# Attention over the pixels of 16 images: the scores as seven products of half blocks, with the steps of an image in turn

## The diff under test

The scores of an image are cut into 2x2 blocks: rows into query halves, the summed channels into channel halves, columns into key halves. Seven products of sums and differences of halves replace eight (168 matmuls of 512 columns for 192). The sums of the left side are made from U on VectorE, those of the right side from the normalised x, and both are split into parts. Products add in PSUM onto copied partial results: ScalarE copies the bank of `E12` to SBUF between its products, VectorE adds the copies to the other blocks. The loop now runs one image at a time: U, scores, V, O. Normalised x, U, P, V have one buffer each (`up` holds the left operands and then P, `tv` the right operands and then V), and all eight banks are used by each step. The scaling of a softmax tile goes to GpSimd, with the column sums of an image. Statistics go by 32x32 transposes on VectorE, not by small matmuls. `blocks_out` still has one buffer; `prob` and `blocks_in` have two.

```diff
...
+        up_hi = sb("up_hi", [P, 2, NT * HN], F32R)
+        up_lo = sb("up_lo", [P, 2, NT * HN], F32R)
+        x_in = sb("x_in", [P, KC, N])
+        prob = sb("prob", [P, 2, N])
+        blocks_in = sb("blocks_in", [P, 2, N])
+        blocks_out = sb("blocks_out", [P, N])
...
+        s1_buf = sb("s1_buf", [P, HN])
+        s125_buf = sb("s125_buf", [P, HN])
...
+            def spill(b, n):
+                sp.wait_ge(s_blocks, NT * b + n + 1)
+                blocks = blocks_out[:].rearrange("p (r t a) -> p r t a", r=NQ, t=NT)
+                for q in range(NQ):
+                    sp.dma_start(scratch[tile_of(n), :, :, q, :].rearrange("r b e -> b r e"),
+                                 blocks[q * Q:(q + 1) * Q, :, :, :].rearrange("b r t a -> b r (t a)")
+                                 ).then_inc(s_spill, 16)
+            def fetch(b, n):
+                sp.wait_ge(s_spill, 16 * NQ * (NT * b + n + 1))
+                if n >= 2:
+                    sp.wait_ge(s_ptlo, NT * b + n - 1)
+                sp.dma_start(blocks_in[:, n % 2, :],
+                             scratch[tile_of(n)].rearrange("r b q e -> (r b) (q e)")).then_inc(s_fetch, 16)
...
+            def normalise(b, n):
+                pool.wait_ge(s_inv, NT * b + n + 1)
+                pool.sem_inc(s_pool_met, 1)
+                nc.gpsimd.tensor_scalar(prob[:, n % 2, :], prob[:, n % 2, :], row_inv[:, n % 2:n % 2 + 1], None,
+                                        ALU.mult).then_inc(s_p, 1)
...
-            def average(waited, s, n, at, index):
-                pe.wait_ge(waited, s + 1)
-                pe.wait_ge(s_free, at - BANKS + 1)
-                nc.tensor.matmul(bank(index)[:, 0:2 * n], avg[:], mom[:, 0:2 * n], start=True, stop=True).then_inc(s_acc, 1)
-            def scores(b, p, t, u_turns=None):
-                if t == 0 and not (isinstance(b, int) and b == 0):
-                    pe.wait_ge(s_colout, b + 2)
-                if not (isinstance(b, int) and b == 0 and t < 2):
-                    pe.wait_ge(s_exp, NT * b + t - 1)
-                tile = slice(t % TH * P, (t % TH + 1) * P)
-                for k in range(KC):
-                    if u_turns:
-                        pe.wait_ge(s_free, u_turns[k] + 1)
-                    for left, right, start, stop in ((u_hi, xn_hi[p], k == 0, False), (u_hi, xn_lo[p], False, False),
-                                                     (u_lo, xn_hi[p], False, k == KC - 1)):
-                        for jh in range(2):
-                            pix = slice(jh * HN, (jh + 1) * HN)
-                            last = nc.tensor.matmul(ps_e[:, t % 2, pix], left[:, k, tile], right[:, k, pix],
-                                                    start=start, stop=stop)
-                last.then_inc(s_e, 1)
...
+            def score_product(p, number, acc, left, rhs, start):
+                for kk in range(KH):
+                    last = three(acc, left_tile(up_hi, left, kk, p), left_tile(up_lo, left, kk, p),
+                                 right(x_hi, tv_hi, rhs, kk), right(x_lo, tv_lo, rhs, kk),
+                                 start and kk == 0, kk == KH - 1, adds=not start)
+                last.then_inc(s_prod[number], 1)
...
+            def p1(b, p):
+                operands(b, p, left="A11")
+                if p >= 2:
+                    pe.wait_ge(s_exp, NT * b + 2 * p - 3)
+                score_product(p, 1, bank_of(p, "E12"), "A11", "B11", True)
+            def p2(b, p):
+                operands(b, p, left="A12")
+                score_product(p, 2, bank_of(p, "E11"), "A12", "B21", True)
+            def p7(b, p):
+                operands(b, p, "S3", "T3")
+                if p >= 2:
+                    pe.wait_ge(s_exp, NT * b + 2 * p - 2)
+                score_product(p, 7, bank_of(p, "E21"), "S3", "T3", True)
+            def p6(b, p):
+                operands(b, p, "S2", "T2")
+                pe.wait_ge(s_s1, PAIRS * b + p + 1)
+                score_product(p, 6, bank_of(p, "E12"), "S2", "T2", False)
+            def p5(b, p):
+                pe.wait_ge(s_s12, PAIRS * b + p + 1)
+                score_product(p, 5, bank_of(p, "E12"), "S1", "T1", False)
+            def p3(b, p):
+                operands(b, p, left="S4")
+                pe.wait_ge(s_s125, PAIRS * b + p + 1)
+                score_product(p, 3, bank_of(p, "E12"), "S4", "B22", False)
+            def p4(b, p):
+                operands(b, p, rhs="T4")
+                pe.wait_ge(s_e22, PAIRS * b + p + 1)
+                score_product(p, 4, bank_of(p, "E21"), "A22", "T4", False)
+            def v_turn(b, j):
+                pe.wait_ge(s_exp, NT * b + HT + j // 2 + 1)
+            def v_turn(b, j):
+                pe.wait_ge(s_exp, NT * b + HT + j // 2 + 1)
+                pix = slice(j * P, (j + 1) * P)
...
+            def body(b, has_next):
+                for kk in range(KH):
+                    for i in range(4):
+                        u_turn(b, kk, i)
+                p1(b, 0)
+                p7(b, 0)
+                p6(b, 0)
+                p2(b, 0)
+                p5(b, 0)
+                for p in range(1, PAIRS):
+                    p1(b, p)
+                    p2(b, p)
+                    p3(b, p - 1)
+                    p6(b, p)
+                    p4(b, p - 1)
+                    p7(b, p)
+                    p5(b, p)
+                v_turn(b, 0)
+                p3(b, PAIRS - 1)
+                v_turn(b, 1)
+                p4(b, PAIRS - 1)
+                for j in range(2, NT):
+                    v_turn(b, j)
+                o_by_chunk(b, 0)
+                if has_next:
+                    o_by_key(b, 1)
+                else:
+                    o_by_chunk(b, 1)
...
+            def copy_s1(b, p):
+                act.wait_ge(s_prod[1], PAIRS * b + p + 1)
+                if at_start(b) and p == 0:
+                    act.wait_ge(s_kdot, DOT_STEPS)
+                else:
+                    act.wait_ge(s_e11, PAIRS * b + p)
+                nc.scalar.activation(s1_buf[:], bank_of(p, "E12"), ACT.Copy).then_inc(s_s1, 1)
...
+            def copy_s12(b, p):
+                act.wait_ge(s_prod[6], PAIRS * b + p + 1)
...
+                nc.scalar.activation(res[:, p % 2, :], bank_of(p, "E12"), ACT.Copy).then_inc(s_s12, 1)
...
+            def exponent(b, n):
+                act.wait_ge(s_shift, NT * b + n + 1)
+                if n >= 2:
+                    act.wait_ge(s_blocks, NT * b + n - 1)
+                at = n // 2 % 2 * 4 + n % 2 * 2
+                nc.scalar.activation(prob[:, n % 2, :], ps[:, at:at + 2, :].rearrange("p a i -> p (a i)"), ACT.Exp,
+                                     bias=neg_shift[:, n % 2:n % 2 + 1],
...
+            def body(b, has_next):
+                for kk in range(KH):
+                    split_pair(b, kk)
+                copy_s12(b, 0)
+                for p in range(1, PAIRS):
+                    copy_s125(b, p - 1)
+                    copy_s1(b, p)
+                    if p >= 3:
+                        split_pt(b, 2 * p - 5)
+                    exponent(b, 2 * p - 2)
+                    copy_s12(b, p)
+                    if p >= 2:
+                        split_pt(b, 2 * p - 4)
...
+            def e11(b, p):
+                dve.wait_ge(s_prod[2], PAIRS * b + p + 1)
+                dve.wait_ge(s_s1, PAIRS * b + p + 1)
+                dve.sem_inc(s_dve_met, 1)
+                nc.vector.tensor_tensor_reduce(out=bank_of(p, "E11"), in0=bank_of(p, "E11"), in1=s1_buf[:], scale=1.0,
+                                               scalar=LOWEST, op0=ALU.add, op1=ALU.max,
+                                               accum_out=max_part[:, p % 2:p % 2 + 1]).then_inc(s_e11, 1)
...
+            def e12(b, p):
+                dve.wait_ge(s_prod[3], PAIRS * b + p + 1)
+                nc.vector.tensor_reduce(max_part[:, 2:3], bank_of(p, "E12"), AX.X, ALU.max).then_inc(s_max12, 1)
+                dve.wait_ge(s_max12, PAIRS * b + p + 1)
+                nc.vector.tensor_tensor(row_max[:, 0:1], max_part[:, p % 2:p % 2 + 1], max_part[:, 2:3],
+                                        ALU.max).then_inc(s_rmax, 1)
+                dve.wait_ge(s_rmax, PAIRS * b + p + 1)
+                shift(2 * p)
...
+            def transpose_blocks(b, n):
+                if not (at_start(b) and n == 0):
+                    dve.wait_ge(s_spill, 16 * NQ * (NT * b + n))
+                dve.wait_ge(s_p, NT * b + n + 1)
+                nc.vector.transpose(blocks_out[:].rearrange("p (q t a) -> p t q a", q=NQ, t=NT),
+                                    prob[:, n % 2, :].rearrange("p (t q a) -> p t q a", q=NQ, a=Q)
+                                    ).then_inc(s_blocks, 1)
...
+            def body(b, has_next):
+                for kk in range(KH):
+                    split_pair(b, kk)
+                if at_start(b):
+                    image_sums(0, res[:].rearrange("p a i -> p (a i)"))
+                e11(b, 0)
```

(284 more changed lines are left out.)

937 lines of the change are left out of this document (415 added, 522 removed).

## The computation

```python
def reference(x, gn_gamma, gn_beta, wq, bq, wk, bk, wv, bv, wp, bp):   # x: 16 x 512 x 32 x 32, f32
    xn = group_norm(x, gn_gamma, gn_beta)                # 32 groups, mean and variance of each image
    q = conv1x1(xn, wq, bq).reshape(B, C, H * W)         # C = 512 channels, H * W = 1024 pixels
    k = conv1x1(xn, wk, bk).reshape(B, C, H * W)
    v = conv1x1(xn, wv, bv).reshape(B, C, H * W)
    energy = jnp.einsum('bci,bcj->bij', q, k) * C ** (-0.5)
    attn = jax.nn.softmax(energy, axis=-1)
    out = jnp.einsum('bij,bcj->bci', attn, v).reshape(B, C, H, W)
    return conv1x1(out, wp, bp) + x
```

## The kernel as it stood

| what | value |
|---|---|
| time, median of 3 runs | 2145.11 us (2145.04 to 2145.16) |
| span of the profiled execution | 2143.8 us |
| TensorE (PE) busy | 2138.1 us, 100% of the span, 9386 matmuls |
| TensorE weight load (PEld) busy | 1756.0 us, 82% |
| VectorE (DVE) busy | 1255.9 us, 59%, 1992 instructions |
| ScalarE (ACT) busy | 522.1 us, 24%, 713 instructions |
| GpSimd (POOL) busy | 32.9 us, 2% |
| granted TensorE clock in the stretch from 500 to 800 us | 1.00 |

### Its profile

How to read it: one execution, slowest core, us unless ns; L and a number is a source line. 1 busy time by engine, 2 the same in 40 slices (tenths; PEclk the granted TensorE clock), 3 DMA queues, 4 the chain that set the end, 5 groups by cost and what they waited for, 6 DMA issues and landing times.

```text
span 2143.8 us, 25779 instructions
## 1 busy us (share of the span) xinstructions
PE 2138.1 (100%) x9386; PEld 1756.0 (82%) x9386; DVE 1255.9 (59%) x1992; ACT 522.1 (24%) x713; POOL 32.9 (2%) x82
## 2 busy tenths in 40 slices
PE   9999999999999999999999999999999999999999
PEld 5888888888888888888888888888888888888887
DVE  8664665646656466564656646466464665646443
ACT  2322222222222122222222222222222222222221
POOL 1000000000000000000000000000000000000000
PEclk9999999999999999999999999999999999999999
DMA  4343342433424244242432424334243342423314
GB/s 147 97 130 108 96 136 85 138 99 116 129 80 137 95 133 138 65 137 94 133 123 80 132 93 135 111 93 133 87 131 109 95 137 84 138 98 118 112 56 137
DMA packets 140717, 240.87 MB, mean 112 GB/s; under 512 B 15664, under 2 KB 81200, under 8 KB 140592
## 3 DMA queue, kind: packets, MB, share of 16 engines
q1 hardware_dynamic: 139200, 236.00, 35.2%
q10 hardware_dynamic: 1392, 3.15, 0.4%
HBM read 138.42 MB, written 100.66 MB: 112 GB/s over the span
## 4 chain that ended last, share of the span: by engine, by line
PE 100%; DVE 0%; POOL 0%; issue 0%; DVEq 0%; POOLq 0%
PE ps_e L446 33%; PE ps_a L387 22%; PE ps_a L388 22%; PE ps_a L389 22%; PE ps_a L503 1%; PE ps_a L515 1%; PE ps_e L497 0%; PE ps_e L425 0%; PE ps_a L430 0%; DVE res L791 0%; POOL kdot L339 0%; DVE t_bias L742 0%; PE ps_e L424 0%; POOL eps L340 0%; DVEq L739 0%
## 5 line engine op out<-in xcount | busy, mean ns | idle before, releaser
L389 PE MATMUL ps_a<-pt_hi,v_lo 128*128 128x512 f32 x992 | 386.6, 390 | 0.0
L388 PE MATMUL ps_a<-pt_lo,v_hi 128*128 128x512 f32 x992 | 386.5, 390 | 0.0
L387 PE MATMUL ps_a<-pt_hi,v_hi 128*128 128x512 f32 x992 | 385.9, 389 | 0.0
L446 PE MATMUL ps_e<-xn_hi,u_hi 128*128 128x512 f32 x1024 | 319.0, 393 | 0.8 <-DVE t_bias L742 0.8
L446 PE MATMUL ps_e<-xn_hi,u_lo 128*128 128x512 f32 x1024 | 315.7, 389 | 0.0
L446 PE MATMUL ps_e<-xn_lo,u_hi 128*128 128x512 f32 x1024 | 315.6, 389 | 0.0
L567 ACT ACTIVATE pt_hi<-blocks_in 128x1024 fp32r<-128x1024 f32 x124 | 131.4, 1060 | 638.2 <-PE ps_a L389 415.7
L760 DVE TENSOR_REDUCE row_max<-ps_e 128x1 f32<-128x1024 f32 x128 | 156.5, 1223 | 197.7 <-PE ps_e L446 195.9
L791 DVE SCALAR_TENSOR_TENSOR res<-ps_a,o_bias,res 128x512 f32<-128x512 f32 x128 | 95.6, 748 | 240.8 <-PE ps_a L389 232.9
L562 ACT ACTIVATE prob<-ps_e,neg_shift 128x1024 f32<-128x1024 f32 x128 | 142.3, 1111 | 377.8 <-DVE neg_shift L762 377.7
L446 PEld LDWEIGHTS ps_e<-xn_lo,u_hi 128*128 128x128 f32 x1024 | 192.2, 188 | 40.7
(11 more groups left out here) (99 smaller groups left out, 2174.5 us busy)
## 6 DMA issues: line engine op xcount, KB each, us to landing
scratch<-blocks_out SPq DMA_DIRECT2D x512, 128.0 KB, 2.3
blocks_in<-scratch SPq DMA_DIRECT2D x128, 512.0 KB, 3.4
res<-x SPq DMA_DIRECT2D x128, 256.0 KB, 3.4
out<-res SPq DMA_DIRECT2D x128, 256.0 KB, 2.0
x_in<-x SPq DMA_DIRECT2D x60, 512.0 KB, 5.2
w_k<-wk ACTq DMA_DIRECT2D x4, 256.0 KB, 5.1
w_q<-wq SPq DMA_DIRECT2D x4, 256.0 KB, 5.8
x<-x ACTq DMA_DIRECT2D x2, 512.0 KB, 10.4
```

Of the source, the lines that this page charges most:

```text
L387: nc.tensor.matmul(acc, left_hi(k), right_hi(k), start=(k == 0), stop=False)
L388: nc.tensor.matmul(acc, left_hi(k), right_lo(k), start=False, stop=False)
L389: last = nc.tensor.matmul(acc, left_lo(k), right_hi(k), start=False, stop=(k == n - 1))
L446: last = nc.tensor.matmul(ps_e[:, t % 2, pix], left[:, k, tile], right[:, k, pix], start=start, stop=stop)
```

## A guess before measuring

The prediction took TensorE to bound the kernel: about 2040 us if kept fed, plus 16 x 9.5 us of stalls and 12 us at the start, about 2200 us; it predicted 2195 us, range 2080 to 2260.

## Timing with the edit

The edit cost 8.4% of the run time.

The changed kernel took 2325.23 us (2323.83 to 2326.76) against 2145.07 us before: a ratio of 1.084 (1.0824 to 1.0855), slower by 180 us. The forecast of slower was right; the size was not, 2195 us with a range up to 2260 us.

The account below looks back on a forecast made before the run.

Parts of the forecast that it names:

- forecast of slower: Whole kernel: the change makes it slower, chance 0.61, against faster 0.36 and same 0.03.
- TensorE bounds the kernel, and some 6.5 us of matmuls an image go: TensorE: starts without gaps; 24 large matmuls and a few small ones fewer an image; kept fed, about 2040 us.
- the few small ones: TensorE: a few small matmuls an image also removed, counted within the about 6.5 us an image.
- The image in turn will not keep TensorE fed; 9.5 us an image are lost: Image loop: no second image to interleave, so TensorE stalls in scores and V, about 9.5 us an image.
- The path before the fifth product: Scores: from first transpose's end, copy out, second transpose, sums and maximum, Exp, ScalarE's copy: about 9 us.
- Twice an image 2.5 to 3 us before the fifth product, and 4 us before O: Scores and V: fifth product 2.5 to 3 us late, twice an image; then 4 us more before O.
- a backlog of VectorE's work: V stage: VectorE has some 25 us of work in 24 us of matmuls; three transposes wait for copies.
- the price of a matmul: TensorE: one large matmul costs 0.228 us, from 48 taking 10.9 us in the kernel before.
- its own sum: Whole kernel: 2040 + 16 x 9.5 + 12, about 2200 us; the prediction given was 2195 us.
- The opening costs 12 us: Start of the kernel: the sums of both sides stand in line, some 12 us once.

## Afterwards

### Why the forecast of slower was right, and its size wrong

The main cause of the 180 us is TensorE's idle time, 190 us more of it than before, because splits and maxima that it needs stand in VectorE's and ScalarE's queues behind softmax tiles that are still being scaled by GpSimd or copied through memory. This is shown: with only the order of the V splits, of a sum and of a maximum changed and the scaling put back on VectorE, the same matmuls took 2093.57 us, 231.7 us less than the changed kernel, and the waits in the loop fell from 173 to 16 us. (A split makes the high and the low part of a tile.)

The account by span: before 2143.8, after 2321.8, so 178 us more. Idle time of TensorE gave +190 us (5.7 to 195.4). Its busy time gave -12 us (2138.1 to 2126.4). With the waits nearly gone the same matmuls were busy for 2054.0 us, so that -12 is -84 us of matmuls that the change removes and about +72 us of matmuls at half clock. The starts bear this out: some 340 matmuls of the changed kernel started at the low clock, at 0.43 instead of 0.228 us apart, which makes about 70 us.

- *TensorE bounds the kernel, and some 6.5 us of matmuls an image go.* Right in direction, somewhat too large: 105 us was counted, and 84 us less busy time is what the run with the order mended and the scaling on VectorE showed, some 88 us without its 22 matmuls at half clock in the opening. That is the 24 large matmuls an image (24 x 0.228 x 16 = 88 us); the few small ones were priced too high, at about 1 us an image. In the kernel before, 576 large matmuls at 0.228 us fill 131.2 of an image's 131.7 us, which leaves them 0.5 us.
- *The image in turn will not keep TensorE fed; 9.5 us an image are lost.* Near: 173 us in 16 images, 10.8 us each. The path before the fifth product was right: the odd tile's transpose waits for the copy out of the single buffer (to 3.65 us after the even one), and sum, maximum, Exp and copy follow it. With only the maximum moved ahead of that transpose the kernel took 2280.33 us and the fifth product's wait was gone. That the size came so near is in part luck: the scaling on GpSimd, which the forecast leaves out, is in these waits, and with it back on VectorE alone they were 104 us, 6.5 us an image.
- *Twice an image 2.5 to 3 us before the fifth product, and 4 us before O.* The shares were off: 71.3 us before the fifth product (4.5 us an image, forecast 5.5) and 101.4 us before O (6.3 us, forecast 4). The wait before O was put down to a backlog of VectorE's work and to transposes that wait for copies. It is mainly order: in the image looked at VectorE stood idle for 4.2 us before the last softmax tile's split, with V tiles behind it whose turn had not come. Moving only the V splits ahead of it won 110.5 us, though VectorE's work stayed the same.
- *The scaling on GpSimd* had no term of its own in the forecast: it was put at nothing without a reason. It took 2.945 us against 0.754 us on VectorE, in the path of every tile; put back on VectorE alone it won 99.5 us. The Trainium skill, "GPSIMD Engine Reference", section 3.1, has an addition 1.96 times slower on GpSimd than on VectorE; for this scaling the traces have 3.9 times, and that is what counts here.
- *The step that failed is the price of a matmul.* The sum took every matmul at the 0.228 us of the kernel before, where TensorE hardly paused. In the changed kernel the granted clock went to 0.5 at 27 gaps in the loop and stayed there for 2.9 to 6.7 us of work, with starts 0.43 us apart. This ate about 72 of the 84 us that were saved, and it is the largest part of the 130 us by which 2195 us was too low. About 26 us more idle time than forecast, some 20 us less saved, and 10 us by which the forecast lay under its own sum make up the rest. That the gaps cause it is shown: with matmuls of constants in them the clock was 0.995, not 0.953. What the half clock costs in time is less clear: that run gained only 20 us, because 43 us came back as longer waits.
- *The opening costs 12 us.* It cost about 15 us of waits.

The time gained by single edits does not add up: 110.5, 45 and 99.5 us make 255 us, all three together 231.7 us. The waits follow one another, and a shorter one lets TensorE reach the next earlier.

### What to carry to other kernels

When fewer matmuls are bought with more steps on other engines, write down each engine's queue in order and look for an operation that waits on memory ahead of one that TensorE needs; here moving one kind of split past another won 110.5 us, more than the 84 us of matmuls saved. Count a gap of several microseconds on TensorE more than its length, since the matmuls behind it may run at half clock, and expect a part of what a faster TensorE gains to come back as waiting. A stage that was hidden by interleaving (a scaling at a quarter of the speed, a copy through one buffer) has to be priced anew when the interleaving goes.

### What was not expected of the hardware

- A gap of 2.5 us before the fifth product was followed by half clock in all 5 cases, one of 3.2 to 3.7 us in 6 of 16; in the loop, those of 1.3 us or less never. So the length of a gap alone did not decide it.
- GpSimd's scaling by one value a partition took 2.945 us for 128x1024 elements, and 1.958 us for 128x512.
- The four copies out of an image's last softmax tile took 4.8 to 5.9 us from the first issue to the fetch (991.91 to 997.32 us in the image looked at, where two loads of `x` had been issued just ahead). The copies of even tiles took 3.6 to 3.8 us, those of the other odd tiles 4.1 to 4.6 us. That the loads are the reason is not shown.
